# Expert rows placed by the routing itself, tiles of 128 rows held stationary, in the first expert layer of a two-layer block

### What is the reference?

```python
x = x + tanh(g_xattn[0]) * L0_xattn(layernorm(x), ctx_512, ...)   # softmax(LN(q kv^T)), kv = ctx @ W_k.T + b_k
x = x + tanh(g_ffn[0]) * L0_ffn(layernorm(x), ...)
x = x + tanh(g_xattn[1]) * L1_xattn(layernorm(x), ctx_512, ...)
x = x + tanh(g_ffn[1]) * L1_ffn(layernorm(x), ...)

def L0_ffn(hidden_states, gate_kernel, gate_proj, up_proj, down_proj):   # 32 experts, top 8, 512 -> 192 -> 512
    routing_weights = softmax(x2d @ gate_kernel)
    routing_weights, selected_experts = top_k(routing_weights, 8)
    routing_weights = routing_weights / sum(routing_weights, axis=-1)
    # rows sorted by expert; group_sizes = how many of the 2048 * 8 entries each expert has
    w0 = ragged_dot(sorted_inputs, gate_proj, group_sizes)
    w1 = ragged_dot(sorted_inputs, up_proj, group_sizes)
    expert_out = ragged_dot(silu(w0) * w1, down_proj, group_sizes)
    return sum over the 8 entries of a token: routing_weight * expert_out
```

### What was edited?

The routing no longer makes a table of row numbers. Each normalised row is extended to 560 floats (512 values, the token's number, its 32 routing weights, zeros), and GpSimd scatters these rows of 2240 bytes to their slots in HBM, 2176 slots per expert; after the last count SyncE writes 128 pad rows behind each expert's rows. The plan is made in the same block by VectorE and TensorE, without HBM. The product with gamma moves from GpSimd to VectorE, and the loop over sequences is written out. A new function works the first experts in tiles of 128 rows: SyncE loads a tile's rows and its 33 extra columns by one number of the plan, two tiles ahead; the rows are transposed in float32 and are then the stationary operand, while 384 columns of gate and up weights move; the hidden values are transposed back, doubled behind column 192, so that five products of 512 columns make the down projection; one scatter-add per tile, in turn into the two sums. TensorE works on one tile's down projection behind the next tile's gate and up. ScalarE issues the weight loads. The diff, cut:

```diff
-DVE_A = 58
+E1, K1 = 32, 8
+ROWS1 = T // P + 1
+META = 1 + E1
+RW = 560
+MAX1 = T * K1 // P + E1
...
-        N1, N2, NT1, NT2 = mem("N1", [P, SJ, D]), mem("N2", [P, SJ, D]), mem("NT1", [P, DC, S]), mem("NT2", [P, DC, S])
+        N1, NT1, NT2 = mem("N1", [P, SJ, D]), mem("NT1", [P, DC, S]), mem("NT2", [P, DC, S])
+        N2 = [mem(f"N2{i}", [P, SJ, RW]) for i in (0, 1)]
...
-            with eng.Fori(0, B - 1) as b:
-                body(b, True)
-            body(B - 1, False)
+            for b in range(B):
+                body(b, b < B - 1)
...
                 sp.wait_ge(zeros_r, 1)
-                sp.dma_start(xn_dram[T:T + P, :], zeros[:]).then_inc(tab_init, 16)
+                sp.wait_ge(pad_r, 1)
+                sp.dma_start(slots[E * ROWS1 * P:(E * ROWS1 + 1) * P, :], pad[:]).then_inc(padded, 16)
...
-                    until(sp, n2_r, SJ * b + SJ)
-                    sp.dma_start(xnv[ds(b, 1)].rearrange("a p j d -> (a p) j d"), N2[:]).then_inc(rows_out, 16)
...
+                sp.wait_ge(counts_r, 1)
+                for e in range(E):
+                    row = sp.value_load(pad_row[0:1, e:e + 1], min_val=0, max_val=(E - 1) * ROWS1 * P + T)
+                    sp.dma_start(slots[ds(row, P), :], pad[:]).then_inc(padded, 16)
+                sp.dma_start(slots[ds(row + P, P), :], pad[:]).then_inc(padded, 16)
+                sp.wait_ge(padded, 16 * (E + 2))
...
+                    if b > 1:
+                        until(act, placed[b % 2], 16 * M * (b // 2))
+                    for j in range(SJ):
+                        act.activation(N2[b % 2][:, j, 0:D], row(b, j), ACT.Identity, bias=nb2[:, j:j + 1],
                                        scale=rstd2[:, j:j + 1]).then_inc(n2_r, 1)
...
-                            out=tab_dram, out_offset=bass.IndirectOffsetOnAxis(ap=slot[:, m:m + 1], axis=0),
-                            in_=entry[:, j, k, :], in_offset=None).then_inc(tab_out, 16)
-
-                def gammas(b):
-                    for j in range(SJ):
-                        until(pool, sn_r, SJ * b + j + 1)
-                        pool.tensor_tensor(sim[:, j, :], sim[:, j, :], gamma[:], ALU.mult).then_inc(sg_r, 1)
+                            out=slots, out_offset=bass.IndirectOffsetOnAxis(ap=slot[:, b, m:m + 1], axis=0),
+                            in_=N2[b % 2][:, j, :], in_offset=None).then_inc(placed[b % 2], 16)
...
-                with pool.Fori(1, B - 1) as b:
+                for b in range(1, B - 1):
                     scatter(b - 1, range(0, 13))
                     power2(b)
-                    scatter(b - 1, range(13, 15))
+                    scatter(b - 1, range(13, 17))
                     power_s(b + 1)
-                    scatter(b - 1, range(15, 24))
-                    gammas(b + 1)
-                    scatter(b - 1, range(24, M))
+                    scatter(b - 1, range(17, M))
...
+                pe.matmul(total[:, 0:E], cst["ones"][:], running[:], start=True, stop=True).then_inc(total_r, 1)
+                pe.wait_ge(plan_r, 1)
+                for n in range(4):
+                    mm = pe.transpose(planp[0:1, n * P:(n + 1) * P], plan[:, n:n + 1], ident[:])
+                mm.then_inc(planp_r, 1)
...
-                def step(b, more):
-                    step = Steps(dve, dve_s, b * DVE_A)
+                def sequence(b, more):
+                    for j in range(SJ):
+                        until(dve, sn_r, SJ * b + j + 1)
+                        dve.tensor_tensor(sim[:, j, :], sim[:, j, :], gamma[:], ALU.mult).then_inc(sg_r, 1)
...
+                    step(dve.tensor_tensor(ew[:], ew[:], mask[:], ALU.mult))
+                    step.settle()
...
                     step.settle()
-                    until(dve, tab_out, 16 * M * b)
-                    step(dve.tensor_tensor(entry[:, :, :, 1].bitcast(F32), w8[:], over(wsum[:], 2, 8), ALU.mult))
-                    step(dve.tensor_copy(entry[:, :, :, 0], ids[:]))
-                    step.settle()
-                    step(dve.tensor_scalar(ids[:], ids[:], float(S), None, ALU.add))
+                    if b > 1:
+                        until(dve, placed[b % 2], 16 * M * (b // 2))
+                    step(dve.tensor_tensor(N2[b % 2][:, :, D + 1:D + META], ew[:], over(wsum[:], 2, E), ALU.mult))
+                    step(dve.tensor_copy(N2[b % 2][:, :, D].bitcast(I32), ids[:, b, :]))
 
                     until(dve, pos_r, b + 1)
-                    dve.tensor_copy(pos_i[:], posp[:, 0:SJ * E]).then_inc(posk_r, 1)
+                    dve.tensor_tensor(addr[:], posp[:, 0:SJ * E].rearrange("p (j e) -> p j e", e=E), base[:],
+                                      ALU.add).then_inc(posk_r, 1)
                     until(dve, posk_r, b + 1)
-                    step(dve.tensor_scalar(low[:], pos_i[:], P - 1, (E * T // P).bit_length() - 1, ALU.bitwise_and,
-                                           ALU.logical_shift_left))
-                    step(dve.tensor_scalar(pos_i[:], pos_i[:], 7, None, ALU.logical_shift_right))
-                    step.settle()
-                    step(dve.tensor_tensor(low[:], low[:], pos_i[:], ALU.add))
-                    step.settle()
-                    step(dve.tensor_tensor(addr[:].rearrange("p j e -> p (j e)"), low[:],
-                                           e16[:].rearrange("p j e -> p (j e)"), ALU.add))
-                    step.settle()
                     hot4 = hot[:].rearrange("p (j k) e -> p j k e", k=K)
...
+                step(dve.tensor_tensor(pad_f[:], total[:, 0:E], base[:, 0, :], ALU.add))
+                step(dve.tensor_copy(count[:], total[:, 0:E]))
+                step.settle()
+                step(dve.tensor_copy(pad_row[:], pad_f[0:1, :]))
+                step(dve.tensor_scalar(count[:], count[:], P - 1, None, ALU.add))
+                step.settle()
+                dve.engine_nop().then_inc(counts_r, 1)
+                step(dve.tensor_scalar(count[:], count[:], P.bit_length() - 1, None, ALU.logical_shift_right))
+                step.settle()
+                step(dve.tensor_scalar(ntile[:], count[:], 1.0, None, ALU.max))
...
+def first_experts(nc, cst, slots, accs, weights, bounds, tabs):
...
+            @block.sync
+            def _(sp):
+                def load(g, s):
+                    at = sp.value_load(tabs[0:1, ds(2 * P + g, 1)], min_val=0, max_val=E * ROWS1)
+                    tile = tiles[ds(at, 1)].rearrange("a p w -> (a p) w")
+                    sp.dma_start(x[s][:], tile[:, 0:D]).then_inc(x_in[s], 16)
+                    sp.dma_start(meta[:, ds(META * g, META)], tile[:, D:D + META]).then_inc(x_in[s], 16)
+
...
+                with sp.Fori(1, pairs) as p:
+                    for s in (0, 1):
+                        until(sp, xt_r, 2 * p + s - 1)
+                        load(2 * p + s, s)
...
+                def tile(p, s, first=False):
+                    if not first:
+                        until(pool, added[s], 16 * p)
+                    pool.sem_inc(landed, 1)
+                    until(pool, x_in[s], 32 * p + 32)
+                    pool.tensor_copy(sidx[:, s:s + 1],
+                                     meta[:, ds((2 * p + s) * META, 1)].bitcast(I32)).then_inc(sidx_r, 1)
+                    until(pool, y_r, 2 * p + s + 1)
+                    until(pool, sidx_r, 2 * p + s + 1)
+                    pool.indirect_dma_start(
+                        out=accs[s], out_offset=bass.IndirectOffsetOnAxis(ap=sidx[:, s:s + 1], axis=0),
+                        in_=y[:, s, :], in_offset=None, compute_op=ALU.add).then_inc(added[s], 16)
+
...
+                def split(e, parity, half, part):
+                    until(act, (gu_s if part < 2 else dn_s)[parity], 16 * half + 16)
+                    if part < 2:
+                        cs = slice(part * DC // 2, (part + 1) * DC // 2)
+                        act.activation(gw[:, parity, 0, cs, :], raw_gu[parity][:, cs, :], ACT.Copy).then_inc(hi_r, 1)
+                    else:
+                        act.activation(dw[:, parity, 0:3:2, :], raw_dn[parity][:], ACT.Copy).then_inc(hi_r, 1)
+                def next_load(e, parity):
+                    until(act, gulo_r, 2 * e + 2)
+                    until(act, dnlo_r, e + 1)
+                    weights.load(act, e + 2, parity)
+                def keep_x(g):
+                    until(act, xt_r, g + 1)
+                    if not isinstance(g, int) or g > 1:
+                        until(act, gu_r, g - 1)
+                    act.activation(x_hi[:, ds(g % 2, 1), :, :].rearrange("p a c t -> p (a c t)"), xtp[:],
+                                   ACT.Copy).then_inc(xhi_r, 1)
+                def keep_h(g):
+                    until(act, ht_r, g + 1)
+                    act.activation(hT_hi[:], htp[:, 0:2 * P], ACT.Copy).then_inc(hhi_r, 1)
+                def result(g, e):
+                    until(act, landed, g + 1)
+                    until(act, dn_r, g + 1)
```

(207 more changed lines are left out.)

152 lines of the change are left out of this document (109 added, 43 removed).

### What does the profiler show before the change?

One profiled execution on the slowest core, in us unless ns is written; L12 is line 12 of the kernel. 1 busy time (PEld: TensorE's weight loads), 2 busy tenths in 40 slices (PEclk: granted clock), 3 DMA queues, 4 the chain that ended last, 5 costly groups with the idle time before them and its releaser, 6 DMA issues. The chain is left out here.

```text
span 2956.7 us, 48176 instructions
## 1 busy us (share of the span) xinstructions
PE 2456.6 (83%) x12326; PEld 1858.9 (63%) x12327; DVE 1576.1 (53%) x2987; ACT 1170.1 (40%) x1995; POOL 1480.1 (50%) x1542
## 2 busy tenths in 40 slices
PE   5421688889888986399999999999999998479997
PEld 3311577778777775256666666666666665478997
DVE  5551344344444443566666666666666664453675
ACT  3320344334333342344444444444444444232554
POOL 2576466556666665334444444444444444056555
PEclk8655798889898898699999999999999999589999
DMA  3111476666677666400000000000000000525785
GB/s 145 47 57 58 126 157 155 132 142 142 153 155 156 153 142 126 151 1 15 15 14 15 14 15 15 15 15 15 15 15 14 15 1 1 190 54 136 234 249 137
DMA packets 97265, 251.57 MB, mean 85 GB/s; under 512 B 16385, under 2 KB 20866, under 8 KB 94978
## 3 DMA queue, kind: packets, MB, share of 16 engines
q0 software_dynamic: 52800, 112.40, 19.8%
q1 hardware_dynamic: 44354, 138.08, 13.3%
HBM read 171.85 MB, written 78.58 MB: 85 GB/s over the span
## 5 line engine op out<-in xcount | busy, mean ns | idle before, releaser
L1231 POOL TENSOR_TENSOR X<-X,s_pT 128x512 f32<-128x512 f32 x256 | 322.8, 1296 | 518.6 <-ACT s_pT L1274 518.6
L827 POOL DMA_INDIRECT sum_a<-e_y,e_sidx x162 | 260.9, 1611 | 111.2 <-issue 63.3
L961 PE MATMUL e_gu<-e_x_hi,e_gu_hi 128*128 128x256 f32 x972 | 284.3, 292 | 11.7 <-issue 9.6
L962 PE MATMUL e_gu<-e_x_lo,e_gu_hi 128*128 128x256 f32 x972 | 282.6, 291 | 0.0
L963 PE MATMUL e_gu<-e_x_hi,e_gu_lo 128*128 128x256 f32 x972 | 281.9, 290 | 0.0
L918 DVE TENSOR_TENSOR e_h<-e_gu,e_sg 64x256 f32<-64x256 f32 (+1 forms) x162 | 68.9, 425 | 330.2 <-ACT e_sg L872 261.8
L800 POOL DMA_INDIRECT e_x<-rows_a,e_gidx x166 | 194.2, 1170 | 98.0 <-POOL e_gidx L797 70.0
L1435 PE MATMUL s_b<-s_pT,kv 128*128 128x512 f32 x512 | 230.6, 593 | 0.0
L1336 DVE TENSOR_REDUCE s_top<-s_a 128x1 f32<-128x512 f32 x256 | 158.9, 683 | 102.5 <-PE s_a L1409 73.2
L961 PEld LDWEIGHTS e_gu<-e_x_hi,e_gu_hi 128*128 128x128 f32 x972 | 196.3, 202 | 19.6 <-issue 15.4
L962 PEld LDWEIGHTS e_gu<-e_x_lo,e_gu_hi 128*128 128x128 f32 x972 | 195.4, 201 | 4.0
(11 more groups left out here) (341 smaller groups left out, 6539.9 us busy)
## 6 DMA issues: line engine op xcount, KB each, us to landing
e_raw_gu<-in_gu_a SPq DMA_DIRECT2D x32, 768.0 KB, 4.4
f_raw_gu<-in_gu_b SPq DMA_DIRECT2D x17, 1408.0 KB, 6.5
e_raw_dn<-in_dn_a SPq DMA_DIRECT2D x32, 512.0 KB, 6.4
f_raw_dn<-in_dn_b SPq DMA_DIRECT2D x17, 768.0 KB, 9.7
t_acc<-sum_a SPq DMA_DIRECT2D x8, 1024.0 KB, 6.7
s_raw<-in_heads SPq DMA_DIRECT2D x16, 512.0 KB, 3.4
s_rawv<-in_heads_v SPq DMA_DIRECT2D x16, 320.0 KB, 3.7
sum_a<-a_zeros SPq DMA_DIRECT2D x18, 256.0 KB
```

The costliest lines, as they stand in the source:

```text
L827: pool.indirect_dma_start(out=accs[s], out_offset=bass.IndirectOffsetOnAxis(ap=sidx[:, s:s + 1], axis=0), in_=y[:, s, :], in_offset=None, ...
L961: pe.matmul(out, w_hi, x_hi[:, c, :], start=(c == 0), stop=False)
L962: pe.matmul(out, w_hi, x_lo[:, c, :], start=False, stop=False)
L1231: pool.tensor_tensor(rows, rows, y[:, j, :], ALU.add).then_inc(x_r, 1)
```

### How long did it take before?

| what | value |
|---|---|
| median of 3 runs | 2960.78 us (2960.05 to 2983.49) |
| profiled execution, its own time | 2958.49 us |
| its span in the profile | 2956.7 us |
| PE busy | 2456.6 us (83%) |
| POOL busy | 1480.1 us (50%) |
| DVE busy | 1576.1 us (53%) |
| ACT busy | 1170.1 us (40%) |
| scatter-adds of the first experts (sum_a<-e_y) | 162 |
| gathers of the first experts (e_x<-rows_a) | 166 |
| scatters of table entries (tab_a<-a_entry) | 128 |
| moved by DMA | 251.57 MB |

### What was predicted before the run?

TensorE was taken to set the pace where the change acts. From 2960.8 us, 155 less for the tiles, 25 more for the write tail and 15 less for table and plan gave 2816; predicted 2815 us, range 2725 to 2920.

### Did it help?

Run time went up by 4.5%.

The kernel after takes 3101.6 us (median of four runs, 3097.0 to 3104.0) beside 2962.4 us for the kernel before: a ratio of 1.045, 95% interval 1.040 to 1.050. The profiled execution spans 3101.1 us, 144.4 us more than before. It is slower, not faster.

The account below looks back on a forecast made before the run.

Parts of the forecast that it names:

- TensorE needs 4.2 us of work per tile: First experts' new tiles of 128 rows: 384-column matmuls at 0.18 us, five at 0.24 and six transposes sum to 4.2 us.
- 4.9 us per tile, 144 tiles, 155 us less: First experts: 81 tiles of 256 rows (860 us) become about 144 of 128 rows at 4.9 us, 705 us.
- the three register loads per pair: TensorE's loop over tile pairs in the first experts: loads named among reasons to take 4.9 us per tile, without own size.
- the chain through ScalarE and VectorE: First experts: each engine does about 3 to 3.5 us per tile, chained with TensorE, more in each expert's first tile.
- TensorE sets the pace, and the gather's wait goes: First experts: TensorE, busy 86%, sets the pace; removing the gathers removes the 3.61 us wait for gathered rows.
- 25 us for the tail of the row writes: Routing: writing 36.7 MB of rows, with 32 pads (9.5 MB) only after the last count, adds 25 us.
- 15 back from the table and plan: End of routing: 15 us regained from the table and plan steps between 291 and 313 us.
- the other side: First experts and routing: tiles kept at 6 us (864 us), writes adding 90 us, about 3055 us; slower was given 0.09.

### Why was the prediction wrong?

**The main cause of the slower kernel.** The loop of the new function over pairs of tiles begins, on TensorE, with three loads of expert numbers from SBUF into registers. They stand behind the last product of one tile and ahead of everything of the next, so nothing of the next tile is issued meanwhile: TensorE idles 2.0 us on average (0.8 to 2.5) at each of 72 turns, 144 us in all, and at the matmuls behind the gap the granted clock falls to 1.2 GHz (0.32 us per 384-column product, 0.18 later). With the same loads put just ahead of the products that use them the kernel took 2959.0 us instead of 3101.6, the same as before the change. Between the first transposes and the last, TensorE was then busy 681 us with the same matmuls instead of 764, at a granted clock of 0.95 instead of 0.83, and idle 200 us instead of 263. With TensorE reading one fixed set of weights for every tile, leaving the loads out altogether, the branch of the loop kept, brought 3028.7 us down to 2907.7. The 143 us are thus the lower clock behind the gaps, for more than half, and the gaps themselves, less what other waits grew by. The Trainium skill (Perfetto Trace Analysis, Sequencer Loop) says that the sequencer pushes an engine instruction into a queue for the engine, where it waits for its semaphores, and starts executing a control instruction in ucode. If a register load counts as a control instruction, these runs agree: the three loads with nothing of the next tile issued left gaps of 2.0 us on average, one load behind six issued transposes left 0.54 us on average, and one behind twelve issued products left 7.4 us in all.

**Predicted: TensorE needs 4.2 us of work per tile.** Right at the faster clock only: there the 384-column products follow each other after 0.18 us and the 512-column ones after 0.23, as forecast, and with no loads and no splits an ordinary tile takes 4.8 us (806.7 to 811.5 us in that run) with a wait of 0.6 in it. The sum put nothing on the slower clock. In the kernel after, at a granted clock of 0.83, TensorE is busy 764 / 146 = 5.2 us per tile.

**Predicted: 4.9 us per tile, 144 tiles, 155 us less.** This is the step that failed. There are 146 tiles, but a tile takes 7.03 us, and the first experts take 1060 us instead of 871, 189 more. The prediction named the three register loads per pair and the chain through ScalarE and VectorE, and put 0.7 us on both together, over its 4.2. Measured, 2.8 us stand there: 1.0 us of longer busy time (83 / 146 = 0.6 of it went when the loads were moved and the clock rose, 43 / 146 = 0.3 with fixed weights), and 1.8 us of idle time, of which 144 / 146 = 1.0 us is the gap at the loads and 94 / 146 = 0.6 the wait for the low part of the hidden rows. So both mechanisms were named and mis-sized, and that a gap lowers the clock was left out. The chain has less work than was estimated (ScalarE and VectorE are busy 2.3 and 2.2 us per tile, 341 and 316 us in all, not 3 to 3.5), but its waits come out once the loads are gone: with fixed weights and no loads TensorE waits 182 us for the low part of the hidden rows, 1.2 per tile. Addresses and waits for weights from registers, which the sum did not have, are worth 73 / 146 = 0.5 (3028.7 us with TensorE reading one fixed set of weights). These waits hide each other: leaving out 30 of 32 splits of weights gave 17 us with the loads at the head of the loop, not far beyond the scatter, and 52 with the loads at their use.

**Predicted: TensorE sets the pace, and the gather's wait goes.** The gather's wait did go, but TensorE was busy 74% of the stretch afterwards, against 86% before. Where 81 tiles were, 146 now pay every cost that comes once per tile, and the register loads are new to the tile loop: in the old kernel TensorE had fetched its bounds once per two experts, outside it.

**Predicted: 25 us for the tail of the row writes, 15 back from the table and plan.** Wrong in sign, to the good: the first transposes start at 271.2 us instead of 318.5, 47 us earlier. 40 of these come from the scatters, whose last is issued at 251.4 us instead of 291.1, a gain that the sum did not have. The row writes run at 266 GB/s with the DMA engines at 0.70, so GpSimd's spacing of 1.26 us per scatter stays the bound. GpSimd now scatters one sequence behind the other almost without a hole; in the kernel before it did the product with gamma in between (4.9 us per sequence) and waited 6 to 8 us for the slots of each of the last three sequences. The pads (33 behind the last count, 9.5 MB, not 32) are issued from 236.3 us on, while the last scatters still run, and from the last scatter to the first transposes 19.8 us pass instead of 27.4.

**Predicted: the other side, if each tile is kept at 6 us and the writes add 90 us, at 3055 us.** The direction came true by its first half alone, at 7.03 us and for another reason, and the writes added nothing. The range, 2725 to 2920 us, held neither that nor the measured time. That the kernel with the loads moved equals the one before is a coincidence: its first experts still take 915 us, 44 more than before, and start 43 us earlier.

**What stays open.** With loads and splits both left out, a tile takes 5.31 us, not 4.9. In the trace of that run TensorE waits 141 us, 83 of them behind the 29 turns to a new expert. There ScalarE is idle 3.4 us where its loop turns, with three register loads, and 1.1 us where it does not, with the same two weight transfers in both; no run moved these loads, so their share is argued, not shown. Nor was it tried which part of the 73 us that the fixed weights brought are addresses and which are waits; TensorE's busy time fell by 43 us with them, from 764 to 721.

### What carries over to other kernels?

Read the order of an engine's instruction stream at the head of its loop: a register load that stands ahead of all work of a turn is paid at every turn, and the same load behind issued matmuls costs much less. Count with an idle gap also what the lower clock behind it costs; here it was 83 of 146 us. When tiles are made smaller, count the costs that come once per tile or turn as well as the work. And expect two waits of similar size in one loop to hide each other: removing the second one first can show almost nothing.
